# Next batch's router product and scores, each one outer piece later

**Profile.** The page is one execution under the profiler, slowest core; times in us unless marked ns, Lnnn a source line. Parts: engine busy times, 40 slices in busy tenths (PEclk is TensorE's granted clock), DMA queues, the critical chain, the costliest instruction groups (busy, mean ns, idle before and its releaser), DMA issues.

```text
span 804.8 us, 18094 instructions
## 1 busy us (share of the span) xinstructions
PE 730.6 (91%) x7388; PEld 340.1 (42%) x7392; DVE 311.0 (39%) x730; ACT 629.7 (78%) x807; POOL 139.6 (17%) x153
## 2 busy tenths in 40 slices
PE   3888599999999999999999999999999997989890
PEld 2444233333333334333333333343375745647370
DVE  7699801011011011013041011034163688577677
ACT  3778399999999999999999999999835554573322
POOL 6344410000000000001000000010110334433253
PEclk9999899999999999999999999999999999999995
DMA  5557686266347256246246246140000000001011
GB/s 151 185 170 197 183 159 79 28 78 89 62 50 94 37 60 81 33 49 81 32 51 82 29 53 81 28 55 2 2 1 0 1 1 27 27 0 53 1 53 53
DMA packets 43987, 50.24 MB, mean 62 GB/s; under 512 B 9365, under 2 KB 31326, under 8 KB 43910
## 3 DMA queue, kind: packets, MB, share of 16 engines
q1 hardware_dynamic: 42502, 48.55, 34.8%
q10 hardware_dynamic: 1408, 0.57, 0.3%
HBM read 31.93 MB, written 17.17 MB: 61 GB/s over the span
## 4 chain that ended last, share of the span: by engine, by line
PE 71%; DVE 11%; ACT 7%; issue 6%; POOL 2%; another core or an unknown queue 1%; DMA 1%; SPq 0%; ACTq 0%; DVEq 0%; POOLq 0%
PE psum L1479 27%; PE psum L1460 25%; PE psum L1615 4%; PE psum L1384 3%; ACT region L717 3%; PE psum L1588 2%; DVE region L1123 2%; PE psum L1561 2%; PE psum L1495 2%; PE psum L1396 2%; DVE ln_v_stats L866 1%; PE psum L1371 1%; PE psum L1538 1%; PE psum L1568 1%; ACT vall L696 1%
## 5 line engine op out<-in xcount | busy, mean ns | idle before, releaser
L717 ACT ACTIVATE region<-psum 128x1024 f32<-128x1024 f32 x512 | 471.1, 1123 | 16.7 <-PE psum L1460 16.7
L1460 PE MATMUL psum<-region 99*32 99x512 bf16 x4096 | 270.7, 381 | 5.6 <-issue 5.4
L1479 PE MATMUL psum<-region 128*32 128x512 f32 x2048 | 269.5, 597 | 2.0 <-ACT region L717 0.8
L1460 PEld LDWEIGHTS psum<-region 99*32 99x32 bf16 x4096 | 118.6, 96 | 212.3 <-issue 152.4
L1032 DVE STREAM_TRANSPOSE region<-psum 128x512 f32<-128x512 f32 x32 | 23.0, 717 | 394.5 <-PE psum L1479 394.4
L1479 PEld LDWEIGHTS psum<-region 128*32 128x32 f32 x2048 | 54.9, 109 | 84.0 <-ACT region L717 54.8
L534 POOL COPY region<-vall 128x512 f32<-128x512 f32 x16 | 11.8, 744 | 388.1 <-PE psum L1479 388.1
L1615 PE MATMUL psum<-w,vall 128*128 128x256 f32 x320 | 70.9, 380 | 0.0
L1588 PE MATMUL psum<-region,w 128*128 128x512 f32 x128 | 61.5, 603 | 5.3 <-DVE vall L1158 5.3
L1615 PEld LDWEIGHTS psum<-w,vall 128*128 128x128 f32 x320 | 60.6, 190 | 10.6 <-issue 2.4
L1384 PE MATMUL psum<-region,wdown 128*128 128x512 f32 x64 | 31.6, 639 | 13.3 <-ACT vall L696 12.6
(11 more groups left out here) (161 smaller groups left out, 637.9 us busy)
## 6 DMA issues: line engine op xcount, KB each, us to landing
region<-qk_parts SPq DMA_DIRECT2D x192, 128.0 KB
qk_parts<-comb SPq DMA_DIRECT2D x48, 256.0 KB, 3.0
xall<-in_L_attn_x SPq DMA_DIRECT2D x8, 512.0 KB, 3.7
out<-region SPq DMA_DIRECT2D x6, 512.0 KB, 3.0
out<-region SPq DMA_DIRECT2D x4, 256.0 KB, 2.2
w<-in_L_ffn_W SPq DMA_DIRECT2D x1, 512.0 KB
w<-in_L_ffn_W SPq DMA_DIRECT2D x2, 256.0 KB
shift_parts<-zeros SPq DMA_DIRECT2D x1, 384.0 KB, 2.3
```

What stands on the lines that cost most here:

```text
L717: act.activation(probs[:, s % PROBS, :], bank(2 * SLOT[s], 2), ACT.Exp, scale=SCALE).then_inc(exp_done, 1)
L1460: ins = pe.matmul(bank(2 * SLOT[s] + c)[strip:strip + 32, :], krows[g][0:ROWS, j, kt * P + strip:kt * P + strip + 32], qrows[g][0:ROWS, j, ...
L1479: ins = pe.matmul(bank(6 + c)[j * 32:(j + 1) * 32, :], vst[g][:, kt, j, :], probs[:, (m * JH + j) % PROBS, c * CHUNK:(c + 1) * CHUNK], sta ...
```

**Old kernel.**

- median of 3 runs: 806.94 us (806.32 to 807.72)
- profiled execution: 806.56 us
- its span: 804.8 us
- TensorE busy: 730.6 us, 91% of the span
- ScalarE (ACT) busy: 629.7 us, 78%
- VectorE (DVE) busy: 311.0 us, 39%
- GpSimd (POOL) busy: 139.6 us, 17%
- mean granted clock of TensorE: 0.978

**Reference program.**

```python
x_mixed = _mix(x, mix_kernel)                       # three neighbouring tokens, weighted
h = jnp.einsum('bsd,pdm->bspm', x_mixed, W1) + b1   # inner product, 9 paths of 64
stacked_paths = jnp.einsum('bspm,pmd->bspd', h, W2) + b2
scores = jnp.tanh(x_mixed @ Wo1 + bo1) @ Wo2 + bo2  # the router
idx = jnp.argmax(scores, axis=-1)
weights = jax.nn.one_hot(idx, P, dtype=stacked_paths.dtype)
collapsed = jnp.einsum('bspd,bsp->bsd', stacked_paths, weights)
return _layernorm(x + collapsed, gamma, beta)
```

**Change tried.** On TensorE the next batch's `hidden` moves from behind the second outer piece to behind the third, and its `route` from behind the third to behind the fourth. On VectorE `route` moves behind the residual statistics and the fourth residual sum. In the gather of the branch for large scores, the source of the rows becomes a parameter (it reads group g where it read group 0); that branch runs only when a flag is set.

```diff
--- before.py
+++ after.py
@@ -290,12 +290,12 @@
         LEVELS = 3
         FFN_STEPS = 24
 
-        def row_loads(eng, n, g, done, shift, pairs=range(len(PART_PAIRS))):
+        def row_loads(eng, n, g, done, shift, pairs=range(len(PART_PAIRS)), source=None):
 
             def heads(w, part_):
                 v = qk_d[w, part_, bass.ds(n, 1), :, :].rearrange(
                     "n (j g d) t -> n g d j t", g=GROUPS, d=S)
-                return v[0, g]
+                return v[0, g if source is None else source]
 
             for r in pairs:
                 qp, kp = PART_PAIRS[r]
@@ -367,7 +367,7 @@
                 sp.wait_ge(ones_ready, 2 * GROUPS)
                 with sp.Fori(0, NPAIR) as n:
                     for g in range(GROUPS):
-                        row_loads(sp, n, 0, max_loaded, False)
+                        row_loads(sp, n, 0, max_loaded, False, source=g)
                         sp.wait_ge(max_split, GROUPS * n + g + 1)
                         for j in range(JH):
                             sp.dma_start(shift_d[bass.ds(n, 1), g, j].rearrange("n r (q i) -> (n q) r i", i=P),
@@ -1295,10 +1295,10 @@
                 if ahead:
                     shift_of_attended(b + 2)
                 second_residual(b, 2, first)
-                route(b + 1)
                 if ahead:
                     residual_stats(b + 2)
                 second_residual(b, 3, first)
+                route(b + 1)
                 while steps[1] < FFN_STEPS:
                     steps[1] += 1
                     dve.sem_inc(dstep, 1)
@@ -1633,12 +1633,12 @@
                     inner(b, k, first)
                 outer(b, 0, first)
                 outer(b, 1, first)
+                outer(b, 2, first)
                 if not last:
                     hidden(b + 1)
-                outer(b, 2, first)
+                outer(b, 3, first)
                 if not last:
                     route(b + 1)
-                outer(b, 3, first)
 
             attended(2, 0)
             pe.wait_ge(acc_read, CHUNKS * GROUPS * NPAIR)
```

**Effect.** Run time went up by 2.6%.

| | before | changed |
|---|---|---|
| median | 807.33 us (806.32 to 808.08, 4 runs) | 827.73 us (826.69 to 829.05, 4 runs) |
| ratio, 95% interval | 1 | 1.0257 (1.0236 to 1.0278) |
| profiled execution | 806.56 us | 829.05 us |
| its span | 804.8 us | 827.3 us |
| TensorE busy | 730.6 us (91%) | 738.9 us (89%) |

The account below looks back on a forecast made before the run. The prediction took the three batch crossings, where four engines pass work round in fixed order, as adding in series: +6.3, +7.4 and +0.8 us make +14.5, plus 1.5 for TensorE's slowed work, +16 us: 823 us, range 817 to 828.

Parts of the forecast that it names:

- +6.3 us at the first crossing: First batch crossing: estimated below the second's +7.4 us because the mix there ends without holding TensorE up.
- +7.4 at the second: Second crossing: additions end at 702.0 us; statistics, fourth sum and argmax put the choices at 708.4 us, against 700.97.
- Slower, by a chain through four engines: First two crossings: later router product delays tanh, scaling, GpSimd's additions, statistics and argmax; slower given 0.95.
- Filling TensorE's wait for the mix gains nothing: Second crossing: third outer piece's bank comes free only about 0.8 us after the router product's old start.
- The price of the clock behind the choices, 1.5 us: TensorE idling about 5 us before the choices twice was charged 1.5 us in all for slowed work.
- The third crossing, 0.8 us: Third crossing: has no statistics of this kind, so pays only the late start, +0.8 us.
- The way to no loss: Additions and statistics end before scores are ready; filled idle pays for 0.8 us starts: about 807 us; same given 0.03.

**Why the forecast had the cause right and the clock's price too small.**

The main cause: on TensorE the change makes the next batch's router product end 4.3 us later at the first crossing and 5.7 us later at the second, counted from the mix. ScalarE scales the attended batch only behind that product's tanh, GpSimd's additions wait for the scaling, and the change also puts VectorE's argmax behind the statistics that need these additions. With only the scaling moved ahead of the tanh, and both new orders kept, the kernel took 809.09 in place of 827.73 us, beside 806.8 us for the kernel before. In the traces the first two crossings then cost 0.3 us together in place of 17.8 us, so 17.5 of the 20.4 us hang on that chain and on the low clock behind its waits.

Step by step, what the forecast said and what came. It was 16 us, as +6.3 us at the first crossing, +7.4 at the second, +0.8 at the third and 1.5 for the clock:

- Slower, by a chain through four engines: right. At the first crossing the choices came 5.9 us later (6.3 forecast), at the second 7.3 us (7.4 forecast). In the second figure two misses cancel: the third outer piece ran at a low clock and the additions ended 5.7 us later in place of 5.3, while the argmax took 1.3 us (717.01 to 718.30 us) in place of 2. In the kernel before it took 2.3 us, as one of its operations ran 1.27 us beside GpSimd's additions; behind them the same operation took 0.23 us.
- Filling TensorE's wait for the mix gains nothing, as its bank is freed only behind the mix: right. The third outer piece waited 5.26 us for the first residual sum, where the router product had waited 4.27 us for the mix, and started 1.0 us later than that product had (0.8 forecast).
- The price of the clock behind the choices, 1.5 us: wrong, and the term that was mis-sized; it came to 4.6 us. The stretch from the choices to the first mask copy grew by 2.2 us at the first crossing (2.83 to 5.02 us) and by 2.4 us at the second (2.84 to 5.24 us), since the granted clock fell to 0.54 and 0.50 behind waits of over 5.8 us, which is at or near the lower of its two levels, 1.2 GHz. With the wait filled by eight products that nobody reads, the clock stayed at 1.00, both stretches were back at 2.83 and 2.84 us, and the kernel took 823.65 us, although work was added. The forecast had a row for this: the router product took 6.04 us after 4.27 us of idle time, and 3.70 us after 1.99. Its difference, 2.3 us, for each of the two waits gives 4.6 us; the forecast charged 1.5 us for both together, without a reason for less.
- The third crossing, 0.8 us: wrong too, as it held nothing for the clock. It cost 2.7 us; the third outer piece, started after 2.98 us of idle time, took 6.24 us where 4.48 us is its length at the full clock, 1.8 us more. That wait was 1 us longer than the router product's 1.99 us before. The wait alone does not decide whether the clock falls there: in two of the experiments the same piece took 4.55 us after the same 2.98 us.
- The sum: in these three places the clock cost 6.4 us (2.2 + 2.4 + 1.8) where 1.5 us stood, 4.9 us more, and the choices came 0.5 us earlier than forecast in all. That is the distance from 16 us to 20.4 us. The third outer piece of the second crossing is not in it: its 2.9 us of low clock (7.33 us in place of 4.48) took the place of the 2.3 us that the router product had paid there. The measured 827.73 us lies at the upper edge of the range (817 to 828), and two of its runs, 828.26 and 829.05 us, lie past it.
- The way to no loss, that the statistics end before the scores are ready: it did not come in the changed kernel, but this is what the moved scaling brought about, and the time was then 809.09 us.

The two new orders are not additive. With VectorE's old order and TensorE's new one the kernel took 817.31 us, with TensorE's old and VectorE's new one 811.71 us, 10.5 and 4.9 us over 806.8 us. Together they cost 20.4 us, 5.0 us more than the sum: TensorE's order makes the additions late, VectorE's puts the argmax behind them, and only with both at once did the clock fall behind the choices, after waits of over 5.8 us. In the two kernels with one new order these waits were 0.67 and 1.5 us long, and the turning of the choices took 0.61 us at the full clock, against 1.02 us with both.

What stayed open: with VectorE's old order and TensorE's new one the median was 4 us above what had been worked out, and the profiled run 2.6 us. In its trace the choices come 0.7 and 1.3 us later than before, VectorE's first product behind them a further 2.2 and 2.0 us, and the inner piece that waits for it takes 1.5 us longer at a granted clock of 0.61 and 0.62. Why VectorE idles about 1 us ahead of that product was not found, nor what the other runs lost.

ScalarE's part in the chain is its order alone: the scaling began at 706.09 us, in step with the end of the last tanh (705.50 + 0.68 us), and at 686.55 us where it stood ahead of it. The Trainium skill says in "PSUM — Partial Sum Buffer", section "Engine vs sequencer instructions": "ScalarE/VectorE/GpSimdE queues are strict FIFO." The trace agrees, with these two times.

On the clock, the Trainium skill says in "TensorE: Matmul & The Clock Gate", section "Part 1: The HAM clock gate (the "warmup" mystery)", under "What's actually happening": "the default state is throttled, and activity releases the throttle." The runs agree behind the choices of the first crossing: a granted clock of 0.54 behind an idle wait, 1.00 with the wait filled.

**What to carry to other kernels.**

An instruction that is moved back on one engine can delay, on every engine that reads its result, all that stands behind the reader, even work that has nothing to do with it, as the scaling here waited behind the tanh; follow each reader's own order, and look for a call whose inputs are ready early and which stands behind the moved one. Before filling an engine's wait, look for what frees the output of the filling work. Where a change makes new waits of several microseconds on TensorE, charge each of them with its own spell of low clock, from nothing up to the price that rows of the same trace show, and let the range hold both ends.

**What the runs showed of the hardware.**

The same idle time of TensorE does not always cost the same. Behind 5.26 us of idle time at the second crossing the third outer piece (4.48 us at the full clock) took 7.33 us in the changed kernel, 6.50 us with VectorE's old order and TensorE's new one, 6.23 us with the scaling ahead of the tanh and 6.02 us with TensorE kept busy at the choices. Behind 2.98 us at the third crossing it took 6.24 us in the changed kernel and with TensorE kept busy, and 4.55 us in the other two; and behind 1.98 to 1.99 us the router product there took 3.70 us in the kernel before and 5.40 us with TensorE's old order and VectorE's new one. So these waits of 2 to 5.3 us cost between nothing and 2.9 us each, and one row of a trace does not give the price of the next wait.

A small VectorE operation was slow beside GpSimd's additions. One of the argmax (L1140, 128x72) took 1.27 us at the first two crossings of the kernel before and of the kernel with VectorE's old order and TensorE's new one, where it was issued while the additions ran and ended 0.1 us behind them. At the third crossing, which has no such additions, and in all other kernels, where it came after their end, it took 0.23 us.
